# Two attention layers on one core: each tile's adjacency load issued one tile later, between the band stores and the band loads

## The chip, the cores and the metric

The kernel runs on one core of one Trainium2 chip. The metric is the device time of one execution in microseconds, the lower the better. The profile comes from one further execution, and its times count from the start of its span.

## The reference

Two graph attention layers over 2048 nodes of 256 features, a residual and a layer norm, all in float32:

```python
def _layer(x, cooccur, wq, bq, wk, bk, wv, bv, scale):
    q = x @ wq.T + bq
    k = x @ wk.T + bk
    v = x @ wv.T + bv
    att = jax.nn.softmax(jnp.einsum('ac,bc->ab', q, k) * scale, axis=-1)
    att = att + cooccur
    return jax.nn.relu(att @ v)
...
h = _layer(x, adj, wq0, bq0, wk0, bk0, wv0, bv0, scale) + (x @ wres.T + bres)
h = _layer(h, adj, wq1, bq1, wk1, bk1, wv1, bv1, scale) + h
out = _layernorm(x + h, axis=-1)
```

`adj` is 2048 x 2048 float32, 16.8 MB, and each layer reads all of it.

## The kernel before

The rows of attention are cut into 16 tiles of 128 per layer, numbered n = 0 to 31 over both layers. Four tiles are a group, for which queries are made (TensorE L960) and results kept together. Float32 is kept as a rounded high part and a low part, so that one product is three matrix products. Nothing schedules the work: each engine's function writes its instructions in a fixed order by hand, with semaphores between engines.

For one tile: TensorE makes four chunks of scores in PSUM (L990). VectorE finds the row maximum (L648 to L658), ScalarE does the softmax's exponential (`softmax(n)`, L437), VectorE inverts the sum (L663) and combines (`combine(n)`, L678): probabilities times the inverse sum plus the adjacency rows, chunk by chunk into `mix`, in the place of the adjacency rows. The result must be transposed for the product with v. VectorE transposes blocks of 32 x 32 only, so the bands of 32 rows are first moved between partitions. ScalarE copies the bands that stay (`copy_own(n)`, L446), and the others go over DRAM: SP stores them from `mix` to `band_scratch` (six DMAs, L228), waits for these (`bounced`), and loads them into `bands` (six DMAs, L233). Stores and loads of one tile are 0.79 MB each. Then `turn_tile(n)` (VectorE L705) transposes `bands` into `turned`; VectorE comes to it one tile later, behind `combine(n+1)`. From `turned`, ScalarE makes the high parts of blocks in `ring` (L428), GpSimd the low parts (L310; in some blocks VectorE, L711), and TensorE multiplies them with v (`mix_block`, L1010). The first mix blocks of a group come five tiles after its first scores.

The last tile of each layer (15 and 31; `by_copies` is false) takes another way. ScalarE reorders its adjacency rows whole into `bands` (`order_adj(n)`, L460), ahead of `softmax(n)` on the same engine. VectorE combines into `probs` (L672), and TensorE transposes the result (`turn_last`, L1041).

The adjacency rows of a tile are 1.05 MB, in four DMAs of 256 KB (`load_adj(n)`, L218), into slot n % 2 of `mix`. `load_adj(n+2)` may go once the stores of tile n have landed and ScalarE has copied its bands (`own_copied`). Nearly all DMAs are issued by SP, in the order that its function has them. After tile 15 it also loads rows of x, and after tiles 27 and 31 it stores a group's results (`out<-y`, L247), waits for them, and loads the next rows of x into the same place (`y<-x_rows`, L241): `replace_rows`.

Of the kernel before, what the change touches and what calls it, by code (L numbers as in the profile page):

```python
# [24 lines left out]
TILES = N // P  # L25
# [6 lines left out]
BANDS = 4  # L32
BAND = 32
LAYERS = 2
ALL = LAYERS * TILES
SLOTS = 2
# [18 lines left out]
def by_copies(n):  # L55

    return n % TILES != TILES - 1


COPIED = [sum(by_copies(k) for k in range(n + 1)) for n in range(ALL)]  # L60
# [4 lines left out]
def two_layer_attention(nc, x, xT, adj, weights, cols, rows, ident_in, out):  # L65
    with ExitStack() as ctx:
# [3 lines left out]
        def sem(name):  # L70
            return ctx.enter_context(nc.semaphore(name))
# [74 lines left out]
        def rows_of(g):  # L146

            return last_y if g == GROUPS - 1 else y
# [10 lines left out]
        adj_ordered = sem("adj_ordered")  # L159
        adj_loaded = [sem(f"adj_loaded{i}") for i in range(SLOTS)]  # L160
        bounced = [sem(f"bounced{i}") for i in range(CHUNKS)]
        own_copied = sem("own_copied")
# [32 lines left out]
        def band(of, i):  # L195
            return of[i * BAND:(i + 1) * BAND]

        def others(i):

            return [at for at in (slice(0, i), slice(i + 1, BANDS)) if at.start < at.stop]  # L200

        @block.sync
        def _(sp):
            def load_qk(layer, w):
                sp.dma_start(qk_raw[:, layer, w], weights[layer][1 - w].rearrange(weight_view, p=P))\
                    .then_inc(qk_loaded[layer], DMA)

            def load_x(i):
                at = slice(i * BANK, (i + 1) * BANK)
                sp.dma_start(x_raw[:, :, at], xT_parts[i]).then_inc(x_loaded[i], DMA)  # L210

            def load_wv(layer):
                sp.dma_start(wv_raw[layer], weights[layer][2].rearrange(weight_view, p=P))\
                    .then_inc(wv_loaded[layer], DMA)

            def load_adj(n):
                for i in range(BANDS):
                    sp.dma_start(band(mix, i)[:, n % SLOTS], adj_rows[n % TILES, i])\  # L218
                        .then_inc(adj_loaded[n % SLOTS], DMA)

            def spread(n):
                if n >= SLOTS:
                    sp.wait_ge(tile_turned, (n - SLOTS + 1) * GROUP)
                for i in range(CHUNKS):
                    sp.wait_ge(combined, n * CHUNKS + i + 1)
                    for at in others(i):
                        rows_at = slice(at.start * BAND, at.stop * BAND)
                        sp.dma_start(scratch[n % SLOTS, i, rows_at], mix[rows_at, n % SLOTS, i * BANK:(i + 1) * BANK])\  # L228
                            .then_inc(bounced[i], DMA)
                for i in range(CHUNKS):  # L230
                    sp.wait_ge(bounced[i], len(others(i)) * DMA * COPIED[n])
                    for at in others(i):
                        sp.dma_start(band(bands, i)[:, n % SLOTS, at],  # L233
                                     scratch[n % SLOTS, i].rearrange("(b c) n -> c b n", b=BANDS)[:, at])\
                            .then_inc(banded[n % SLOTS], DMA)

            def load_rows(g, pair):
                to = rows_of(g)[:, 2 * pair:2 * pair + 2]
                loaded = last_loaded if g == GROUPS - 1 else row_loaded
                for i in range(BANDS):  # L240
                    sp.dma_start(band(to, i), x_groups[g, i, :, 2 * pair:2 * pair + 2]).then_inc(loaded[pair], DMA)  # L241

            def store(g, pair):
                of = rows_of(g)[:, 2 * pair:2 * pair + 2]
                sp.wait_ge(normed, g * GROUP + 2 * pair + 2)
                for i in range(BANDS):
                    sp.dma_start(out_groups[g, i, :, 2 * pair:2 * pair + 2], band(of, i)).then_inc(stored[pair], DMA)  # L247

            def replace_rows(g):
                for pair in range(2):  # L250
                    store(g, pair)
                for pair in range(2):
                    sp.wait_ge(stored[pair], BANDS * DMA * (g + 1))
                    load_rows(g + 1, pair)

            load_qk(0, 0)
            load_x(0)
            load_x(1)
            load_x(2)
            load_x(3)  # L260
            sp.dma_start(wres_raw, weights[0][3].rearrange(weight_view, p=P)).then_inc(wres_loaded, DMA)
            load_wv(0)
            load_adj(0)
            load_qk(1, 0)
            load_qk(1, 1)
            load_wv(1)
            load_adj(1)
            for n in range(ALL):
                if by_copies(n):
                    spread(n)  # L270
                    sp.wait_ge(own_copied, COPIED[n] * BANDS)
                else:
                    sp.wait_ge(adj_ordered, n // TILES + 1)
                if n + SLOTS < ALL:
                    load_adj(n + SLOTS)
                if n == TILES - 1:
                    sp.wait_ge(bv_made, 1)
                    for pair in range(2):
                        load_rows(0, pair)
                if n == TILES + 2 * GROUP + 3:  # L280
                    replace_rows(0)
                if n == TILES + 3 * GROUP + 3:
                    replace_rows(1)
                    for pair in range(2):
                        load_rows(GROUPS - 1, pair)
            for pair in range(2):
                store(GROUPS - 2, pair)
            store(GROUPS - 1, 0)
            for pair in range(2):
                sp.wait_ge(stored[pair], BANDS * DMA * GROUPS)  # L290
# [943 lines left out]
```

## Time and profile before

| | |
|---|---|
| median of 3 runs | 473.61 us (472.79 to 475.95) |
| profiled execution | 473.67 us |
| its span | 471.9 us |
| TensorE busy | 440.6 us, 93% of the span |
| VectorE busy | 353.8 us, 75% |
| ScalarE busy | 257.7 us, 55% |
| GpSimd busy | 159.7 us, 34% |
| moved by DMA | 89.36 MB, mean 189 GB/s |

Busy time is the time in which an engine works on at least one instruction. Waits in a timeline stand in square brackets at the end of a row: how long the engine was idle before it, and which instruction released it.

### The profile page before, as it was taken

To read this page: it belongs to the slowest core of one execution; us is meant where nothing else is said; L and a number is where in the kernel's file an instruction comes from. 1 tells how busy PE (TensorE), PEld (TensorE's weight loads), DVE (VectorE), ACT (ScalarE), POOL (GpSimd) and SP (SyncE) were. 2 spreads that over 40 slices of the span, in tenths; PEclk is the share of its full clock that TensorE was granted. 3 is DMA by queue.
4 is the path that set the end of the run, shared out by engine and by line. 5 is a ranking of instruction groups with operands and counts; after the bars stand their busy time and mean duration, and the time that the engine had idled before them with its cause. 6 is when DMAs were issued, how large, how long until landed. Compare 5 with 4: busy or idle time off the path is not lost.

```text
span 471.9 us, 6279 instructions
## 1 busy us (share of the span) xinstructions
PE 440.6 (93%) x2084; PEld 364.9 (77%) x2084; DVE 353.8 (75%) x630; ACT 257.7 (55%) x400; POOL 159.7 (34%) x140
## 2 busy tenths in 40 slices
PE   7999989999999999998999977799999999988991
PEld 6788778888888888886888866588888888866781
DVE  3656989777588678899437897677799889699754
ACT  5456547576354765664416555466655665373530
POOL 2100001363244444583510000443446344465551
PEclk9999989999999999999999999899999999999997
DMA  8909888888589798893001887888879876985012
GB/s 280 235 28 239 225 242 229 244 236 215 156 227 238 204 232 226 251 217 79 1 0 48 241 237 215 244 248 235 242 236 251 245 185 177 240 241 170 30 33 56
DMA packets 43711, 89.36 MB, mean 189 GB/s; under 512 B 9500, under 2 KB 15520, under 8 KB 39584
## 3 DMA queue, kind: packets, MB, share of 16 engines
q1 hardware_dynamic: 42464, 88.38, 69.2%
q10 hardware_dynamic: 1152, 0.60, 0.5%
q8 instruction: 16, 0.26, 0.3%
q14 instruction: 15, 0.12, 0.1%
q0 software_dynamic: 64, 0.00, 0.0%
HBM read 63.25 MB, written 25.69 MB: 188 GB/s over the span
## 4 chain that ended last, share of the span: by engine, by line
PE 59%; DVE 15%; DMA 8%; ACT 6%; SPq 5%; issue 3%; POOL 2%; POOLq 0%; DVEq 0%; ACTq 0%
PE psum L1010 27%; PE psum L990 24%; DVE chunk_max L648 4%; PE psum L960 4%; DMA band_scratch<-mix 3%; DVE mix L678 3%; ACT probs L437 3%; PE psum L970 2%; ACT bands L446 2%; DMA turned<-x_columns 2%; POOL ring L310 2%; DVE turned L705 2%; DMA mix<-adj 1%; SPq L233 1%; PE psum L1029 1%
## 5 line engine op out<-in xcount | busy, mean ns | idle before, releaser
L310 POOL TENSOR_TENSOR ring<-turned,ring 128x512 fp32r<-128x512 f32 x112 | 146.7, 1338 | 284.1 <-ACT ring L428 284.1
L990 PE MATMUL psum<-x_hl,q_hl 128*128 128x512 f32 x768 | 182.1, 393 | 10.2 <-ACT probs L437 10.0
L1010 PE MATMUL psum<-ring,v_hl 128*128 128x512 f32 x744 | 177.9, 394 | 6.4 <-ACT ring L428 5.4
L990 PEld LDWEIGHTS psum<-x_hl,q_hl 128*128 128x128 f32 x768 | 144.0, 189 | 41.6 <-issue 11.9
L1010 PEld LDWEIGHTS psum<-ring,v_hl 128*128 128x128 f32 x744 | 139.3, 189 | 40.6 <-issue 5.5
L437 ACT ACTIVATE probs<-psum,exp_bias 128x2048 f32<-128x2048 f32 x32 | 63.1, 1971 | 93.7 <-DVE exp_bias L658 93.6
L648 DVE TENSOR_REDUCE chunk_max<-psum 128x1 f32<-128x512 f32 x128 | 81.6, 679 | 13.4 <-PE psum L990 13.2
L428 ACT ACTIVATE ring<-turned 128x512 fp32r<-128x512 f32 x128 | 72.3, 623 | 29.5 <-PE psum L1010 17.6
L446 ACT ACTIVATE bands<-mix 32x512 f32<-32x512 f32 x120 | 75.4, 629 | 23.1 <-DVE mix L678 20.8
L678 DVE SCALAR_TENSOR_TENSOR mix<-probs,inv_sum,mix 128x512 f32<-128x512 f32 x120 | 82.2, 748 | 2.0 <-DMA mix<-adj 1.0
L705 DVE STREAM_TRANSPOSE turned<-bands 128x512 f32<-128x512 f32 x120 | 74.5, 678 | 8.4 <-issue 7.4
L663 DVE RECIPROCAL inv_sum<-row_sum 128x1 f32<-128x1 f32 x32 | 5.0, 155 | 42.7 <-ACT probs L437 42.6
L970 PE MATMUL psum<-wv_hl,x_hl 128*128 128x258 f32 x192 | 28.9, 283 | 0.4 <-ACT row_const L359 0.4
L970 PEld LDWEIGHTS psum<-wv_hl,x_hl 128*128 128x128 f32 x192 | 26.8, 189 | 1.6 <-issue 0.7
L711 DVE TENSOR_TENSOR ring<-turned,ring 128x512 fp32r<-128x512 f32 x16 | 16.0, 1003 | 14.2 <-ACT ring L428 14.2
L960 PE MATMUL psum<-x_hl,m_hl 128*128 128x512 f32 x96 | 23.3, 392 | 0.8 <-DVE m_hl L586 0.8
L405 ACT ACTIVATE q_hl<-psum,q_bias 128x512 fp32r<-128x512 f32 x16 | 10.7, 687 | 23.0 <-PE psum L960 23.0
L960 PEld LDWEIGHTS psum<-x_hl,m_hl 128*128 128x128 f32 x96 | 17.9, 188 | 4.6 <-DVE m_hl L586 1.0
L643 DVE TENSOR_TENSOR v_hl<-psum,v_hl 128x512 fp32r<-128x512 f32 x16 | 10.6, 677 | 7.5 <-ACT v_hl L416 7.5
L725 DVE SCALAR_TENSOR_TENSOR x1T<-psum,x1T 128x512 f32<-128x512 f32 x16 | 10.2, 669 | 7.5 <-PE psum L1010 4.7
L635 DVE SCALAR_TENSOR_TENSOR q_hl<-psum,q_bias,q_hl 128x512 fp32r<-128x512 f32 x16 | 11.2, 736 | 2.3 <-ACT q_hl L405 2.3
L672 DVE SCALAR_TENSOR_TENSOR probs<-probs,inv_sum,bands 128x512 f32<-128x512 f32 x8 | 11.7, 1523 | 0.1
(77 smaller groups left out, 214.8 us busy)
## 6 DMA issues: line engine op xcount, KB each, us to landing
mix<-adj SPq DMA_DIRECT2D x128, 256.0 KB, 5.5
band_scratch<-mix SPq DMA_DIRECT2D x60, 192.0 KB, 4.1
bands<-band_scratch SPq DMA_DIRECT2D x60, 192.0 KB, 2.8
band_scratch<-mix SPq DMA_DIRECT2D x60, 128.0 KB, 3.9
bands<-band_scratch SPq DMA_DIRECT2D x60, 128.0 KB, 2.7
band_scratch<-mix SPq DMA_DIRECT2D x60, 64.0 KB, 3.6
bands<-band_scratch SPq DMA_DIRECT2D x60, 64.0 KB, 2.7
turned<-x_columns SPq DMA_DIRECT2D x4, 512.0 KB, 7.3
```

Of the source, the lines that this page charges most:

```text
L310: pool.tensor_tensor(ring_block(jj, 1), turned_block(jj), ring_block(jj, 0).bitcast(F32), ALU.subtract).then_inc(pool_lo, 1)
L428: nc.scalar.activation(ring_block(jj, 0), turned_block(jj), ACT.Copy).then_inc(mix_hi, 1)
L437: nc.scalar.activation(to, of, ACT.Exp, bias=exp_bias[:, n % 2:n % 2 + 1], scale=1.0, accum_out=row_sum[:, n % 2:n % 2 + 1]).then_inc(expe ...
L446: nc.scalar.activation(band(bands, i)[:, n % SLOTS, i], band(mix, i)[:, n % SLOTS, i * BANK:(i + 1) * BANK], ACT.Copy).then_inc(own_copied, 1)
L648: nc.vector.reduce_max(chunk_max[:, n % 2, c:c + 1], psum[:, c, :], AX.X).then_inc(chunk_maxed, 1)
L678: nc.vector.scalar_tensor_tensor(mix[:, n % SLOTS, at], probs[:, at], inv_sum[:, n % 2:n % 2 + 1], mix[:, n % SLOTS, at], ALU.mult, ALU.ad ...
L705: nc.vector.transpose(piece(gg, k, q).rearrange("p (j i c) -> p j i c", j=QUARTER, i=BANDS), bands[:, n % SLOTS, :, q * P:(q + 1) * P] .re ...
L711: nc.vector.tensor_tensor(ring_block(jj, 1), turned_block(jj), ring_block(jj, 0).bitcast(F32), ALU.subtract).then_inc(dve_lo, 1)
L960: ins = nc.tensor.matmul(pair[:, jc, :], m_hl[:, layer, a, ic, jc * P:(jc + 1) * P], x_hl[:, b, ic, at], start=(i == 0 and ic == 0), stop= ...
L970: ins = nc.tensor.matmul(bank_pair[:, k, 0:WIDE], x_hl[:, a, ic, t * P:(t + 1) * P], wv_hl[:, layer, b, ic, :], start=(i == 0 and ic == 0) ...
L990: ins = nc.tensor.matmul(psum[:, c, :], q_hl[:, gg % 2, a, jc, t * P:(t + 1) * P], x_hl[:, b, jc, c * BANK:(c + 1) * BANK], start=(i == 0 ...
L1010: ins = nc.tensor.matmul(z_ps[:, cc, :], v_hl[:, a, j, cc * P:(cc + 1) * P], ring[:, jj % RING, b], start=(j == 0 and b == 0 and a == 0), ...
```

## The change

`load_adj` leaves the end of a tile's turn on SP and moves into `spread`, between the tile's stores and its loads. There it loads the rows of tile n+1 and not of n+2. The first of them is called in tile 1, the last in tile 30. The wait ahead of it is now for ScalarE's work on tile n-1, whose slot is filled.

```diff
+            def next_adj(n):
+
+                if 1 <= n < ALL - 1:
+                    if by_copies(n - 1):
+                        sp.wait_ge(own_copied, COPIED[n - 1] * BANDS)
+                    else:
+                        sp.wait_ge(adj_ordered, n // TILES)
+                    load_adj(n + 1)
+
             def spread(n):
...
                             .then_inc(bounced[i], DMA)
+                next_adj(n)
                 for i in range(CHUNKS):
                     sp.wait_ge(bounced[i], len(others(i)) * DMA * COPIED[n])
...
             for n in range(ALL):
                 if by_copies(n):
                     spread(n)
-                    sp.wait_ge(own_copied, COPIED[n] * BANDS)
                 else:
-                    sp.wait_ge(adj_ordered, n // TILES + 1)
-                if n + SLOTS < ALL:
-                    load_adj(n + SLOTS)
+                    next_adj(n)
...
                 if n == TILES + 3 * GROUP + 3:
                     replace_rows(1)
+                    sp.wait_ge(own_copied, COPIED[ALL - 1] * BANDS)
                     for pair in range(2):
                         load_rows(GROUPS - 1, pair)
```

The orders of TensorE, VectorE, ScalarE and GpSimd are the same in both. SP's, at the end of layer 0, before: the last store of tile 14, its six band loads, and the adjacency rows of tiles 16 and 17.

```order
L228 DMA band_scratch<-mix 96x512 [waits combined]
L233 DMA bands<-band_scratch 32x3x512 [waits bounced0]
L233 DMA bands<-band_scratch 32x512 [waits bounced1]
L233 DMA bands<-band_scratch 32x2x512
L233 DMA bands<-band_scratch 32x2x512 [waits bounced2]
L233 DMA bands<-band_scratch 32x512
L233 DMA bands<-band_scratch 32x3x512 [waits bounced3]
L218 DMA mix<-adj 32x2048 [waits own_copied]
L218 DMA mix<-adj 32x2048 x3
L218 DMA mix<-adj 32x2048 [waits adj_ordered]
L218 DMA mix<-adj 32x2048 x3
```

The same place now, where the first `mix<-adj` are the rows of tile 15 and the second those of tile 16.

```order
L237 DMA band_scratch<-mix 96x512 [waits combined]
L218 DMA mix<-adj 32x2048 [waits own_copied]
L218 DMA mix<-adj 32x2048 x3
L243 DMA bands<-band_scratch 32x3x512 [waits bounced0]
L243 DMA bands<-band_scratch 32x512 [waits bounced1]
L243 DMA bands<-band_scratch 32x2x512
L243 DMA bands<-band_scratch 32x2x512 [waits bounced2]
L243 DMA bands<-band_scratch 32x512
L243 DMA bands<-band_scratch 32x3x512 [waits bounced3]
L218 DMA mix<-adj 32x2048 [waits own_copied]
L218 DMA mix<-adj 32x2048 x3
```

The adjacency rows of tile 15 moved from behind the band loads of tile 13 to between the stores and the band loads of tile 14; those of tile 17 now follow the stores of tile 16.

SP's order between tiles 27 and 28, before: from the last band load of tile 27 over the adjacency rows of tile 29 and the exchange of result rows to the first store of tile 28.

```order
L233 DMA bands<-band_scratch 32x3x512 [waits bounced3]
L218 DMA mix<-adj 32x2048 [waits own_copied]
L218 DMA mix<-adj 32x2048 x3
L247 DMA out<-y 32x2x256 [waits normed]
L247 DMA out<-y 32x2x256 x3
...
L241 DMA y<-x_rows 32x2x256 [waits stored1]
L241 DMA y<-x_rows 32x2x256 x3
L228 DMA band_scratch<-mix 96x512 [waits combined,tile_turned]
```

Now, down to the adjacency rows of tile 29:

```order
L243 DMA bands<-band_scratch 32x3x512 [waits bounced3]
L257 DMA out<-y 32x2x256 [waits normed]
L257 DMA out<-y 32x2x256 x3
...
L251 DMA y<-x_rows 32x2x256 [waits stored1]
L251 DMA y<-x_rows 32x2x256 x3
L237 DMA band_scratch<-mix 96x512 [waits combined,tile_turned]
...
L237 DMA band_scratch<-mix 96x512 [waits combined]
L218 DMA mix<-adj 32x2048 [waits own_copied]
L218 DMA mix<-adj 32x2048 x3
```

The adjacency rows of tile 29 moved from ahead of the exchange of rows to behind it and behind the stores of tile 28.

## Rows read from the trace of the kernel before

**Rows 1.** The page: the span, and busy time by engine.

```profile
span 471.9 us, 6279 instructions
PE 440.6 (93%) x2084; PEld 364.9 (77%) x2084; DVE 353.8 (75%) x630; ACT 257.7 (55%) x400; POOL 159.7 (34%) x140
```

**Rows 2.** Line L218 over the whole run: who waited for it (us, times).

```profile
  ACT bands L460: 1.8, 1
  DVE mix L678: 1.0, 1
```

**Rows 3.** The chain that ended last, 360 to 372 us (start, us).

```profile
360.93 5.44 PE psum L1010 x24
366.37 2.72 PE psum L960 x12
```

**Rows 4.** Timeline of 30 to 98 us (start, us; idle before it in brackets).

```profile
42.91 2.74 DVE L678 SCALAR_TENSOR_TENSOR mix<-probs,inv_sum,mix 128x512 f32<-128x512 f32 x4
43.69 4.21 SPq L228 DMA_DIRECT2D band_scratch<-mix  x6
...
52.26 2.74 DVE L678 SCALAR_TENSOR_TENSOR mix<-probs,inv_sum,mix 128x512 f32<-128x512 f32 x4
...
73.72 0.48 PE L970 MATMUL psum<-wv_hl,x_hl 128*128 128x258 f32 x2 [0.35 <-ACT row_const L359]
```

**Rows 5.** Line L218 in 96 to 98 us, and its landings in 285.4 to 287.5.

```profile
L218 SPq DMA_DIRECT2D mix<-adj x4: 421/421/427, 96.1 to 97.5; - x4
DMA to landing us min/median/max: 3.5/4.6/5.6
...
DMA to landing us min/median/max: 3.5/5.4/6.3
```

**Rows 6.** Timeline of the last tiles of layer 0.

```profile
162.16 2.74 DVE L678 SCALAR_TENSOR_TENSOR mix<-probs,inv_sum,mix 128x512 f32<-128x512 f32 x4
...
194.91 2.74 DVE L678 SCALAR_TENSOR_TENSOR mix<-probs,inv_sum,mix 128x512 f32<-128x512 f32 x4
...
200.47 1.90 ACT L460 ACTIVATE bands<-mix 128x2048 f32<-128x2048 f32 x1
...
206.05 6.64 POOL L310 TENSOR_TENSOR ring<-turned,ring 128x512 fp32r<-128x512 f32 x4 [1.90 <-ACT ring L428]
```

**Rows 7.** Timeline of the first tiles of layer 1.

```profile
254.29 2.74 DVE L678 SCALAR_TENSOR_TENSOR mix<-probs,inv_sum,mix 128x512 f32<-128x512 f32 x4
...
263.47 2.75 DVE L678 SCALAR_TENSOR_TENSOR mix<-probs,inv_sum,mix 128x512 f32<-128x512 f32 x4
...
293.51 2.74 DVE L678 SCALAR_TENSOR_TENSOR mix<-probs,inv_sum,mix 128x512 f32<-128x512 f32 x4 [0.99 <-DMA mix<-adj]
...
299.39 2.49 DVE L705 STREAM_TRANSPOSE turned<-bands 128x512 f32<-128x512 f32 x4 [3.13 <-issue]
```

**Rows 8.** The same stretch: busy by engine, granted clock, DMA share, GB/s.

```profile
265.00:305.00 40.00, 31.44 (x142) 25.21 (x141) 34.05 (x62) 20.36 (x31) 4.16 (x4) 0.96 0.85 236
```

**Rows 9.** Timeline of tiles 27 to 31.

```profile
379.01 2.74 DVE L678 SCALAR_TENSOR_TENSOR mix<-probs,inv_sum,mix 128x512 f32<-128x512 f32 x4
...
385.88 1.82 SPq L218 DMA_DIRECT2D mix<-adj  x4
387.74 3.81 SPq L247 DMA_DIRECT2D out<-y  x8
...
398.33 3.06 SPq L228 DMA_DIRECT2D band_scratch<-mix  x6
...
400.88 2.74 DVE L678 SCALAR_TENSOR_TENSOR mix<-probs,inv_sum,mix 128x512 f32<-128x512 f32 x4
...
407.93 2.49 DVE L705 STREAM_TRANSPOSE turned<-bands 128x512 f32<-128x512 f32 x4 [4.31 <-issue]
...
423.09 1.92 ACT L460 ACTIVATE bands<-mix 128x2048 f32<-128x2048 f32 x1 [1.80 <-DMA mix<-adj]
```

## The prediction

> **What bounds the kernel now.** I read the page first, for what the span of 471.9 us is made of: TensorE is busy 440.6 us of it, 93% [rows 1]. Any gain has to come out of the other 31 us, and any loss has to put new idle time into TensorE. Next, who ever waited for an adjacency load: two waits in the whole run, 1.8 and 1.0 us [rows 2]. In the steady stretches the chain that ended last runs on TensorE alone: 5.44 us for the 24 matmuls of mixing, as much for the 24 of the scores, and 2.72 us of queries once in four tiles [rows 3]. So the average tile takes (4 x 10.88 + 2.72) / 4 = 11.56 us. What else must fit in that is a matter of latency, and nothing of it shows as a wait before. The change is about just that latency, so the views that decide are the timelines of single tiles.
>
> I name the times of tile n (0 to 31, over both layers): C(n) is the start of the combine on VectorE (L678, in tiles 15 and 31 L672). It reads the adjacency rows of tile n, and its four chunks release the band stores.
>
> **What the change moves.** No DMA is added or dropped, and the orders of TensorE, VectorE, ScalarE and GpSimd are as before. Before, the adjacency rows of tile n+2 are issued after the band loads of tile n, and then have a whole tile until combine n+2. Now the rows of tile n+1 are issued between the stores and the band loads of tile n. They become a chain: combine n, its stores issued, adjacency issued, landed, combine n+1. The added waits cost nothing by themselves: `own_copied` of tile n-1 and `adj_ordered` are ScalarE's work on the tile before, which it does ahead of the softmax that this tile's combine needs. What counts is what is queued behind the stores now.
>
> The price of the chain. First, from C(n) to the end of the stores' issue. In tile 1 the stores start 0.8 us after the combine (42.91, 43.69) and take 4.21 us to issue [rows 4]; since the last store waits for the combine's fourth chunk, and one issue takes about 0.4 us, it cannot end before 2.74 + 0.4 = 3.1 us after the combine's start. That is 3.1 to 5.0 us; I take the middle, 4.0. Second, from the first adjacency issue to the landing of all four: the fourth is issued 1.4 us after the first (96.1 to 97.5), and the slowest lands 5.6 us after its issue in one tile and 6.3 us in another [rows 5]. That is 7.0 to 7.7 us. In these rows the band loads stand ahead in the queue; in the changed kernel only the tail of the stores does, so I take a value near the lower end, 7.1 us. Third, 0.1 us to the combine. The loop is 4.0 + 7.1 + 0.1 = 11.2 us a tile. That is over the 10.88 us of a plain tile and under the average of 11.56 us. So steady stretches lose nothing (a combine that starts 1 us late is caught up at the next queries), but wherever something tighter than the average stood, the load is late next.
>
> The Trainium skill, DMA: Bandwidth & Descriptors, Rules for kernel authors, says to issue a DMA early, compute, and wait for it late. It speaks against this change, and the trace agrees so far as an early issue leaves 2.8 us of waits in a whole run [rows 2].
>
> There are four such places. **The start.** Adjacency 2 was issued at 39.19; now it goes out when the stores of tile 1 have been issued, 43.69 + 4.21 = 47.9 [rows 4], and lands at 55.0. C(2) was 52.26 [rows 4] and becomes 55.1: **+2.8 us**. Behind C(2), ScalarE's and VectorE's work on the second layer's weights runs in order, up to the row constant for which TensorE waits at 73.72 [rows 4], so all of it reaches TensorE, which is full from there on.
>
> **The end of layer 0.** C(11) is 162.16 and C(14) 194.91 [rows 6]: three tiles in 32.75 us, where the loop asks 33.6, so C(14) is 0.9 us late. Adjacency 15 is issued at 195.8 + 4.0 = 199.8 and lands at 206.9. ScalarE's `order_adj(15)` (L460) needs it and began at 200.47 [rows 6]: 6.4 us late. ScalarE runs in order: behind `order_adj` stand the split of x1, the softmax of tile 15, and the hi parts of four mix blocks, for which GpSimd and then TensorE wait (GpSimd's four lo parts start at 206.05, right behind ScalarE [rows 6]). TensorE has just four blocks in hand. **+6.4 us**, since this chain already ended on GpSimd and not on TensorE.
>
> **The start of layer 1.** Four tiles run in C(16) 254.29 to C(20) 293.51, 9.8 us each, the first of them in 9.18 (263.47) [rows 7], since TensorE has no mixing to do there. Now adjacency 17 to 20 hold them to 11.2 each: C(20) is 254.29 + 44.8 = 299.1. But what TensorE waits for is the transpose of tile 19 behind combine 20, and that stood at 299.39, after 3.13 us of idling for the band loads of tile 19 [rows 7]. Now the stores of a tile go out at once. Combine 20 ends at 301.8; the band loads of tile 19 are behind adjacency 20 in the queue, which lands at 299.0, and 0.79 MB at this stretch's 236 GB/s [rows 8] take 3.3 us more, 302.3. So the transpose starts at about 302.0: **+2.6 us**, not 5.6.
>
> **The end of layer 1.** SP's trip for the result rows comes between tiles 27 and 28. Before, adjacency 29 was issued at 385.88 ahead of it, then `out<-y` at 387.74, `y<-x_rows` when that had landed, and the stores of tile 28 only at 398.33 [rows 9]. With the 2.6 us, C(27) is 381.6 for 379.01 [rows 9], adjacency 28 goes out at 385.6, the band loads by 390.1, `out<-y` at 390.2. Ahead of it in the queue are 1.84 MB, 7.8 us at 236 GB/s from 387, so it lands and lets `y<-x_rows` go at about 396.5; the stores of tile 28 are issued from 400.2 to 403.3. Only then goes adjacency 29, landing at 410.4, and combine 29 starts at 410.5, where C(29) was 400.88 [rows 9]: 9.6 us late. C(30) is one loop on, 421.7; adjacency 31 is issued at 425.7 and lands at 432.8. `order_adj(31)`, which started at 423.09 [rows 9], is 9.7 us late, and softmax 31, the hi parts and combine 31 stand behind it as in layer 0. **+9.7 us**, the 2.6 included.
>
> The covers that go: for `order_adj` the whole tile that the early load had; for the rows of `out<-y` the fact that the next adjacency was already out.
>
> **The clock.** Between 265 and 305 us TensorE idles 8.6 us in all and its granted clock averages 0.96 of the upper level, 2.4 GHz [rows 8], some 0.04 x 40 = 1.6 us lost. The new stalls at both layer ends are longer, but the mixing behind each is paced by GpSimd for its first 6.6 us [rows 6]. Between 0 and 3 us, I take **+1**.
>
> The sum: 2.8 + 6.4 + 9.7 + 1.0 = 19.9 us. The profiled execution took 473.67 us, the median of the runs is 473.61: **493.6 us**.
>
> **Rivals.** *The landing stays at its upper row.* With 7.7 us the loop is 11.8, over the average tile. The start costs 3.4. C(14) is 162.16 + 35.4 = 197.6, `order_adj(15)` at 209.3, 8.8 late. Layer 1's start costs 4.9, and C(29), C(30) and `order_adj(31)` slip to 13.8 late in all. With the clock that is 27 us, **501 us**. For it: the two rows of landing lie that far apart. Against it: nothing but stores is ahead of the load now.
>
> *The landing is short.* Of the four loads of one tile the fastest landed 3.5 us after its issue [rows 5]. If the last does, the landing is 1.4 + 3.5 = 4.9 us and the loop 9.0, under even layer 1's first tiles. Then the start costs 0.5 (52.8), layer 0's end 203.8 - 200.47 = 3.3, layer 1's start nothing. At its end adjacency 29 lands at about 406.4, C(30) is 416.9, adjacency 31 lands at 425.8: 2.7 late. **480 us.** Against it: four loads are 1.05 MB, 4.4 us at 236 GB/s, to be put behind the first issue's delay and ahead of the last's landing.
>
> The Trainium skill, DMA: Bandwidth & Descriptors, Anatomy of one DMA, gives one DMA as 2.0 us plus its bytes at 436 GB/s, by which four of 256 KB take an estimated 4.4 us. By that page the time would be near this rival's; the landings of [rows 5] do not agree with it.
>
> *The bands come sooner (not slower).* VectorE idles 3.13 us ahead of the transpose of tile 19 and 4.31 us ahead of that of tile 28 [rows 7, 9], for band loads whose stores stood behind an adjacency load in the queue. Stores now go ahead of it. If adjacency lands before each combine needs it, those 7.4 us come back: **466 us**. It decides where landing takes under 9.2 - 4.0 = 5.2 us everywhere and the trip for the rows does not hold up adjacency 29. The second condition contradicts SP's order as it stands.
>
> **How the numbers follow.** My forecast has 0.62 (489 to 499, from landings of 6.8 to 7.4 us and the clock's 0 to 3); the slow landing 0.20; the short one 0.13; the last 0.05. The range of 8 in 10 takes the forecast, most of the slow rival and the upper part of the short one: 483 to 503. One per cent, 4.7 us, is about what a measurement tells from no change; all cases but the last are beyond it: slower 0.93, same 0.02, faster 0.05.
>
> **What would show it.** Right: `order_adj` (L460 before) waits some 6 us for `mix<-adj` in layer 0 and more in layer 1; combines in the first tiles of layer 1 are 11.2 us apart, each ended by `mix<-adj`; C(29) starts with the landing of adjacency 29, some 17 us after C(28); TensorE idles at both layer ends. Steps would be wrong if the slowest of four loads lands in under 5 us, if tiles 8 to 14 are more than 11.6 us apart on average (the slow rival), or if the clock falls in more than two further places.

## The result, and the profile after

The changed kernel takes 499.78 us (499.13 to 501.34, 4 runs) against 473.25 us for the kernel before beside it: 1.056 times as long, 95% interval 1.0522 to 1.0598, or 26.5 us slower. The forecast was 493.6 us. The profiled execution took 499.38 us, its span is 497.8 us. Lines below the edit stand 8 to 10 lines further down, so L686 is the combine (L678 before), L713 the transpose of bands (L705), L468 `order_adj` (L460), L243 the band loads (L233), L237 the band stores (L228).

The page of the changed kernel, for [rows 1]:

```profile
span 497.8 us, 6278 instructions
PE 453.7 (91%) x2084; PEld 374.6 (75%) x2084; DVE 353.2 (71%) x630; ACT 257.8 (52%) x400; POOL 158.8 (32%) x140
```

TensorE is busy 13.1 us longer for the same matmuls, with a granted clock of 0.956 on average for 0.986 before (2.4 GHz is 1); the mean of one score matmul rose from 393 to 401 ns. The rest of the longer span, 12.8 us, is idling. The clock by fortieths of the span, in tenths, before and now:

```profile
PEclk9999989999999999999999999899999999999997
PEclk9999969999999999979999997899999999798997
```

Who waited for adjacency (L218, whole run), for [rows 2]:

```profile
  DVE mix L686: 23.8, 18
  ACT bands L468: 11.0, 2
```

From two waits to twenty, 34.8 us in all. Now the transfers, from section 6 of the page (KB each, median us from issue to landing). Before, the six band stores landed in 4.1, 3.9 and 3.6 us by size and the band loads in 2.8, 2.7 and 2.7.

```profile
mix<-adj SPq DMA_DIRECT2D x128, 256.0 KB, 4.9
band_scratch<-mix SPq DMA_DIRECT2D x60, 192.0 KB, 2.6
bands<-band_scratch SPq DMA_DIRECT2D x60, 192.0 KB, 5.9
```

The stores gained 1.5 us and the loads lost 3.1: the adjacency rows changed sides, from ahead of the stores to ahead of the loads. Next the timelines that answer to [rows 4, 6, 7 and 9] (start, us; idle before in brackets). The start and the end of layer 0:

```profile
54.84 2.74 DVE L686 SCALAR_TENSOR_TENSOR mix<-probs,inv_sum,mix 128x512 f32<-128x512 f32 x4 [2.44 <-DMA mix<-adj]
...
77.72 0.48 PE L978 MATMUL psum<-wv_hl,x_hl 128*128 128x258 f32 x2 [0.35 <-ACT row_const L367]
...
201.30 2.74 DVE L686 SCALAR_TENSOR_TENSOR mix<-probs,inv_sum,mix 128x512 f32<-128x512 f32 x4 [0.21 <-DMA mix<-adj]
...
205.33 1.85 SPq L218 DMA_DIRECT2D mix<-adj  x4
...
212.47 1.91 ACT L468 ACTIVATE bands<-mix 128x2048 f32<-128x2048 f32 x1 [5.51 <-DMA mix<-adj]
...
217.84 7.61 PE L1018 MATMUL psum<-ring,v_hl 128*128 128x512 f32 x24 [5.46 <-ACT ring L436]
```

Combine 2 waits 2.44 us for its rows, and the stretch of full TensorE begins 4.0 us late (77.72 for 73.72). Adjacency 15 goes out 4.03 us after combine 14 and lands 7.1 us later; ScalarE's reordering waits 5.51 us, and TensorE 5.46 behind it. The first tiles of layer 1 and tiles 28 to 31:

```profile
266.30 2.74 DVE L686 SCALAR_TENSOR_TENSOR mix<-probs,inv_sum,mix 128x512 f32<-128x512 f32 x4
...
278.44 2.74 DVE L686 SCALAR_TENSOR_TENSOR mix<-probs,inv_sum,mix 128x512 f32<-128x512 f32 x4 [2.98 <-DMA mix<-adj]
...
312.66 2.74 DVE L686 SCALAR_TENSOR_TENSOR mix<-probs,inv_sum,mix 128x512 f32<-128x512 f32 x4 [1.99 <-DMA mix<-adj]
...
316.34 2.49 DVE L713 STREAM_TRANSPOSE turned<-bands 128x512 f32<-128x512 f32 x4 [0.94 <-ACT bands L454]
...
396.72 2.74 DVE L686 SCALAR_TENSOR_TENSOR mix<-probs,inv_sum,mix 128x512 f32<-128x512 f32 x4
...
415.91 3.07 SPq L237 DMA_DIRECT2D band_scratch<-mix  x6
419.03 1.85 SPq L218 DMA_DIRECT2D mix<-adj  x4
426.85 2.74 DVE L686 SCALAR_TENSOR_TENSOR mix<-probs,inv_sum,mix 128x512 f32<-128x512 f32 x4 [6.55 <-DMA mix<-adj]
...
449.24 1.91 ACT L468 ACTIVATE bands<-mix 128x2048 f32<-128x2048 f32 x1 [5.51 <-DMA mix<-adj]
```

Four tiles of layer 1 take 46.4 us for 39.2, and combine 29 waits 6.55 us. The reordering of tile 31 stands at 449.24 for 423.09, 26.15 us late, which is about the whole loss (the span grew by 25.9 us).

What I had not foreseen stands in a stretch in which TensorE is full, here at tile 9, VectorE alone:

```profile
142.35 2.74 DVE L686 SCALAR_TENSOR_TENSOR mix<-probs,inv_sum,mix 128x512 f32<-128x512 f32 x4
...
157.53 2.49 DVE L713 STREAM_TRANSPOSE turned<-bands 128x512 f32<-128x512 f32 x4 [1.32 <-issue]
```

These are its combine and its transpose, 15.2 us apart: VectorE waits for the band loads, of which the slowest landed 6.8 us after its issue, while 5.7 was the fastest. Before, the same two stood 13.0 us apart, and nothing was waited for:

```profile
138.32 2.74 DVE L678 SCALAR_TENSOR_TENSOR mix<-probs,inv_sum,mix 128x512 f32<-128x512 f32 x4
...
151.32 2.48 DVE L705 STREAM_TRANSPOSE turned<-bands 128x512 f32<-128x512 f32 x4
```

Where a bracket of a transpose names ScalarE's copy, that was done long before, and the wait was for the other semaphore, of the loads.

### The profile page after: what moved, and what is told of

It is laid out like the page before. It is cut to its first block, busy times and chain, and to the rows that moved or that the text cites. A ratio compares the mean times of both kernels' runs of the same rounds, so it can differ in the third digit from the quotient of the medians.

```text
span 497.8 us, 6278 instructions
## 1 busy us (share of the span) xinstructions
PE 453.7 (91%) x2084; PEld 374.6 (75%) x2084; DVE 353.2 (71%) x630; ACT 257.8 (52%) x400; POOL 158.8 (32%) x140
## 3 DMA queue, kind: packets, MB, share of 16 engines
q1 hardware_dynamic: 42464, 88.38, 73.6%
## 4 chain that ended last, share of the span: by engine, by line
PE 35%; DMA 21%; SPq 17%; DVE 15%; ACT 6%; issue 4%; POOL 0%; POOLq 0%; DVEq 0%; ACTq 0%
PE psum L1018 16%; PE psum L998 11%; DMA bands<-band_scratch 11%; DMA mix<-adj 8%; DVE mix L686 6%; SPq L218 6%; SPq L243 5%; SPq L237 5%; ACT probs L445 3%; PE psum L968 3%; PE psum L978 2%; DVE chunk_max L656 2%; DMA turned<-x_columns 2%; ACT bands L454 2%; DVE probs L680 1%
## 5 line engine op out<-in xcount | busy, mean ns | idle before, releaser
L998 PE MATMUL psum<-x_hl,q_hl 128*128 128x512 f32 x768 | 187.5, 401 | 9.7 <-ACT probs L445 9.5
L1018 PE MATMUL psum<-ring,v_hl 128*128 128x512 f32 x744 | 181.8, 401 | 15.3 <-ACT ring L436 14.2
L1018 PEld LDWEIGHTS psum<-ring,v_hl 128*128 128x128 f32 x744 | 142.6, 194 | 50.4 <-ACT ring L436 13.9
L998 PEld LDWEIGHTS psum<-x_hl,q_hl 128*128 128x128 f32 x768 | 148.0, 194 | 42.5 <-issue 11.4
L686 DVE SCALAR_TENSOR_TENSOR mix<-probs,inv_sum,mix 128x512 f32<-128x512 f32 x120 | 82.2, 747 | 24.2 <-DMA mix<-adj 23.8
L656 DVE TENSOR_REDUCE chunk_max<-psum 128x1 f32<-128x512 f32 x128 | 80.6, 677 | 8.8 <-PE psum L998 8.7
L713 DVE STREAM_TRANSPOSE turned<-bands 128x512 f32<-128x512 f32 x120 | 74.6, 678 | 7.5 <-ACT bands L454 4.8
L978 PEld LDWEIGHTS psum<-wv_hl,x_hl 128*128 128x128 f32 x192 | 26.8, 189 | 1.6 <-issue 0.7
L719 DVE TENSOR_TENSOR ring<-turned,ring 128x512 fp32r<-128x512 f32 x16 | 16.1, 1009 | 14.2 <-ACT ring L436 14.2
L651 DVE TENSOR_TENSOR v_hl<-psum,v_hl 128x512 fp32r<-128x512 f32 x16 | 10.6, 675 | 7.5 <-ACT v_hl L424 7.5
L643 DVE SCALAR_TENSOR_TENSOR q_hl<-psum,q_bias,q_hl 128x512 fp32r<-128x512 f32 x16 | 11.2, 735 | 2.3 <-ACT q_hl L413 2.3
```

The lines of the kernel that those rows point to most:

```text
L656: nc.vector.reduce_max(chunk_max[:, n % 2, c:c + 1], psum[:, c, :], AX.X).then_inc(chunk_maxed, 1)
L686: nc.vector.scalar_tensor_tensor(mix[:, n % SLOTS, at], probs[:, at], inv_sum[:, n % 2:n % 2 + 1], mix[:, n % SLOTS, at], ALU.mult, ALU.ad ...
L713: nc.vector.transpose(piece(gg, k, q).rearrange("p (j i c) -> p j i c", j=QUARTER, i=BANDS), bands[:, n % SLOTS, :, q * P:(q + 1) * P] .re ...
L978: ins = nc.tensor.matmul(bank_pair[:, k, 0:WIDE], x_hl[:, a, ic, t * P:(t + 1) * P], wv_hl[:, layer, b, ic, :], start=(i == 0 and ic == 0) ...
L998: ins = nc.tensor.matmul(psum[:, c, :], q_hl[:, gg % 2, a, jc, t * P:(t + 1) * P], x_hl[:, b, jc, c * BANK:(c + 1) * BANK], start=(i == 0 ...
L1018: ins = nc.tensor.matmul(z_ps[:, cc, :], v_hl[:, a, j, cc * P:(cc + 1) * P], ring[:, jj % RING, b], start=(j == 0 and b == 0 and a == 0), ...
```

## The experiments

`LATE` is the set of tiles whose adjacency rows are issued as in the change (between the stores and the band loads of the tile before); all others go as before. The experiments that name a `LATE` are the kernel before with this edit; the others give their own. All but the kernel before with half the bytes have the changed kernel's last wait for `own_copied` too.

```diff
+                if n + 1 in LATE:      # in spread(n), behind the stores
+                    (wait for own_copied or adj_ordered of tile n-1)
+                    load_adj(n + 1)
...
-                if n + SLOTS < ALL:
+                if n + SLOTS < ALL and n + SLOTS not in LATE:
                     load_adj(n + SLOTS)
```

The kernel before beside them took 476.11 us (first four), 475.59 us (second four) and 475.63 us (last four), so I go by ratios; 1% is 4.7 us.

**`LATE = (15, 31)`.** 

> Only the adjacency rows of tiles 15 and 31 are issued late, as in the changed kernel; all others as before. Theory 1 (a late load costs what the reordering behind it is late, at both layer ends): layer 0, 194.9 + 4.0 + 7.1 = 206.0 against 200.5 is 5.5 us; layer 1, issue at 421.1, landing 428.2 against 423.1, is 5.1 us; 484.3 us in all. Theory 2 (what costs is that band loads stand behind an adjacency load in the queue, in the 28 other tiles): 473 to 476 us.

Measured 485.24 us, ratio 1.0196 (1.0133 to 1.0258), 9.3 us. In the timeline `order_adj(15)` starts at 207.05 for 200.47, 6.6 us late where 5.5 were forecast; combine 14 was itself 0.5 late:

```profile
195.43 2.74 DVE L687 SCALAR_TENSOR_TENSOR mix<-probs,inv_sum,mix 128x512 f32<-128x512 f32 x4
...
199.47 1.85 SPq L219 DMA_DIRECT2D mix<-adj  x4
...
207.05 1.91 ACT L469 ACTIVATE bands<-mix 128x2048 f32<-128x2048 f32 x1 [5.96 <-DMA mix<-adj]
```

The issue comes 4.0 us after the combine, as forecast, and the reordering 7.6 us behind it, where the landing was put at 7.1. The loss is near theory 1's 10.6 us, which lies inside the interval; theory 2 asked for no loss.

**`LATE = (29,)`.** 

> Only the adjacency rows of tile 29 are issued late, behind the exchange of result rows. Without them ahead, the exchange goes some 4 us sooner, the rows of tile 29 land at about 404.5 and combine 29 is 3.7 us late, but the transpose of tile 28 stands where it did. Theory 1 as in the prediction's sum: the lateness reaches the end only where tile 31 is late too, so 0 to 1 us here, 473.5 to 474.5 us. If each late combine costs its own lateness: 477.3 us.

Measured 474.04 us, ratio 0.9965 (0.9934 to 0.9996): no loss, at most a small gain. Combine 29 waits 3.95 us and starts 3.1 us late, for 3.7 expected, and little of it is left a tile later:

```profile
403.93 2.74 DVE L687 SCALAR_TENSOR_TENSOR mix<-probs,inv_sum,mix 128x512 f32<-128x512 f32 x4 [3.95 <-DMA mix<-adj]
...
416.51 2.74 DVE L687 SCALAR_TENSOR_TENSOR mix<-probs,inv_sum,mix 128x512 f32<-128x512 f32 x4
```

Combine 30 is 0.9 us behind its time before (415.62). The transpose of tile 28 stands behind combine 29 on VectorE. It had waited for its bands until 407.93 before and does so here until 408.82, so the late combine hides in that wait. That explains this case; whether a late combine 29 costs more in the changed kernel, where the stores of tile 28 are late too, it does not tell.

**`LATE = (17, 18, 19, 20)`.** 

> Only the adjacency rows of tiles 17 to 20 are issued late. Theory 1 with the size that the changed kernel's trace shows: the transpose of tile 19 comes 5.0 us late, 478.6 us; with the prediction's own 2.6 us, 476.2 us. If the lateness of combine 20 were what counts: 7.1 us, 480.7 us.

Measured 480.75 us, ratio 1.0108 (1.0056 to 1.0159), 5.1 us, theory 1 with the size from the changed kernel's trace. The prediction's 2.6 us was too low: the transpose of tile 19 starts at 304.22 in this trace for 299.39, 4.8 us late. The interval, 2.7 to 7.5 us, leaves room for the third forecast, 7.1 us, the lateness of combine 20. The trace does not bear it out: combine 20 is 7.1 us late (300.60 for 293.51), but combine 21 only 4.8 (312.50 for 307.67).

```profile
300.60 2.74 DVE L687 SCALAR_TENSOR_TENSOR mix<-probs,inv_sum,mix 128x512 f32<-128x512 f32 x4 [1.87 <-DMA mix<-adj]
304.22 2.49 DVE L714 STREAM_TRANSPOSE turned<-bands 128x512 f32<-128x512 f32 x4 [0.88 <-ACT bands L455]
```

**All of the change but tiles 15, 16 and 31.** 

> The changed kernel with the adjacency rows of tiles 15, 16 and 31 issued as before. Theory 1: layer 0's end loses only what combine 14 is late, 6.4 us instead of 12.0, and the last softmax waits for its scores instead of its reordering, some 4.4 us sooner: 489.8 us. Theory 2: 498 to 500 us, since the band loads stand as in the changed kernel.

Measured 494.46 us, ratio 1.0406 (1.0336 to 1.0477). That is 7.3 us less than the changed kernel's 1.056, where theory 1 said 10 and theory 2 said 0 to 2. The ends count, and most of the loss is elsewhere. Theory 1's 10 us was too much, in part because `order_adj(15)` still waits 2.4 us for rows that were issued early: they stand right behind the late rows of tile 14 and the band loads of tile 13.

**`LATE = (2,)`.** 

> Only the adjacency rows of tile 2 are issued late. Combine 2 is 2.6 to 2.8 us late and TensorE's full stretch begins that much later: 476.3 us. If TensorE's longer idling also keeps its clock at the lower level for longer, as in the changed kernel (10.2 us instead of 3.4 from 61 us on), 477.3 us.

Measured 477.67 us, ratio 1.0062 (1.0036 to 1.0088), 2.9 us. The combine waits 3.2 us. The clock falls for longer too: between 60 and 75 us it averages 0.66 here and 0.89 before, and combine 5 is 5.0 us late in this trace where combine 2 is 3.6. The runs' 2.9 us do not settle whether the clock's share reaches the end.

```profile
60.00:75.00 15.00, 13.08 (x48) 11.36 (x49) 12.07 (x24) 6.13 (x11) 0.00 (x0) 0.66 0.87 250
```

**`LATE` = 6 to 14 and 22 to 28.** 

> Only the adjacency rows of tiles 6 to 14 and 22 to 28 are issued late, the stretches in which TensorE is full. By the prediction the loop of 11.2 us is under the average tile and nothing is lost but 0 to 1 us: 473.3 to 474.3 us. By the changed kernel's trace, in which the band loads land some 15 us after their combine and VectorE waits for them, 2.4 us in layer 0 and 0.8 in layer 1: 476.5 us.

Measured 485.9 us, ratio 1.0236 (1.0173 to 1.0298), 11.2 us. Both sizes were far too low: full stretches do lose time. Its waits (us in total, times, longest us):

```profile
DVE turned L714 <- issue: 11.5, 5, 5.1
DVE mix L687 <- DMA mix<-adj: 8.6, 9, 1.9
...
DVE turned L714 <- ACT bands L455: 6.2, 9, 2.2
```

All 8.6 us of waiting for adjacency lie inside the two stretches. Of the 17.7 us for bands only 6.0 do; 4.2 and 5.1 us are the transposes of tiles 19 and 28, which had waited 3.13 and 4.31 before, and 2.2 us that of tile 3. So inside the stretches VectorE waits for both, and a run that gives each its share is missing. Band loads land 5.6 to 5.7 us after issue, for 2.7 to 2.8.

The 11.2 us are not all lost in the stretches either. By lateness against the trace of the kernel before, the first stretch loses 3.5 us up to combine 14 (198.43 for 194.91) and the second 2.0 (combine 21 is 6.0 late, combine 28 8.0), 5.5 us in all. The other 6.7 come at their ends, where this edit puts two adjacency loads into one turn of SP, a late one and the next early one. `order_adj(15)` waits 2.40 us for its rows and stands 6.0 us late. In tile 27's turn adjacency 28 goes at 390.23 and adjacency 29 at 394.92, and the exchange of result rows and the stores of tile 28 (409.85 for 398.33) follow these; `order_adj(31)` stands 12.2 us late.

```profile
390.23 1.84 SPq L219 DMA_DIRECT2D mix<-adj  x4
...
394.92 1.82 SPq L219 DMA_DIRECT2D mix<-adj  x4
...
409.85 4.02 SPq L229 DMA_DIRECT2D band_scratch<-mix  x6
```

The changed kernel has neither double turn.

**The late load behind the band loads** (kernel before, `load_adj(n + 2)` at the end of tile n replaced by `load_adj(n + 1)` with the change's waits). 

> The adjacency rows of tile n+1 are issued in tile n as in the changed kernel, but behind its band loads. Theory 1: the loop of combine, stores, band loads, adjacency, landing is 6.9 + 7.2 = 14.1 us a tile and holds every tile; with the ends about 87 us more than before, 561 us. Theory 2 (band loads behind adjacency are what costs): the band loads are ahead again, so under 500 us.

Measured 589.57 us, ratio 1.241 (1.2343 to 1.2477), 114 us. The direction and the mechanism are theory 1's, the time is 28 us over its 561; the loop is 14.8 us here and not 14.1, since the load takes 7.8 us behind band loads, close to the upper of the two rows of landing.

```profile
150.13 2.74 DVE L681 SCALAR_TENSOR_TENSOR mix<-probs,inv_sum,mix 128x512 f32<-128x512 f32 x4
...
157.02 1.82 SPq L219 DMA_DIRECT2D mix<-adj  x4
164.93 2.74 DVE L681 SCALAR_TENSOR_TENSOR mix<-probs,inv_sum,mix 128x512 f32<-128x512 f32 x4 [3.29 <-DMA mix<-adj]
```

Given a late load, the change put it in the better of two places. Here nothing stands behind adjacency that did not before, so lateness alone can do this harm.

**An early load between stores and band loads** (all of `bounced` and `own_copied` of tile n awaited, then `load_adj(n + 2)`, then the band loads). 

> The adjacency rows of tile n+2 are issued in tile n, a whole tile early as before, but between its stores (once these have landed) and its band loads. No combine waits for adjacency. Theory 1: band loads land some 16 us after their combine, two tiles then take about 23.9 us instead of 23.1, and the layer ends are not touched: 478 to 484 us. Theory 2: the whole loss of the changed kernel, 495 to 500 us.

Measured 516.73 us, ratio 1.0861 (1.0818 to 1.0905), 41 us. Nobody waits for adjacency in this trace, and the loss is greater than the changed kernel's. So theory 1's 4 to 10 us were far too low, and theory 2's idea is right though its number is not: band loads that come late cost much without any late adjacency. They come later here than in the changed kernel. SP waits until the tile's stores have landed and only then issues adjacency, so the band loads of tile 9 go 4.2 us after the stores' issue has ended, for 1.9 in the changed kernel and 0.05 before. The 41 us are the price of that wait and of the place together, and no bound for the changed kernel's share. Waits, and tile 9 and its transpose:

```profile
DVE turned L710 <- issue: 39.2, 12, 8.9
```

```profile
148.17 2.74 DVE L683 SCALAR_TENSOR_TENSOR mix<-probs,inv_sum,mix 128x512 f32<-128x512 f32 x4
...
165.20 2.49 DVE L710 STREAM_TRANSPOSE turned<-bands 128x512 f32<-128x512 f32 x4 [2.00 <-ACT bands L451]
...
174.20 2.74 DVE L683 SCALAR_TENSOR_TENSOR mix<-probs,inv_sum,mix 128x512 f32<-128x512 f32 x4
```

The transpose of tile 9 starts 17.0 us after its combine. It stands ahead of tile 11's maxima on VectorE, and combine 11 follows 9.0 us after it. That is a loop over two tiles, 26.0 us here, where TensorE needs 2 x 11.56.

**Half the bytes of adjacency**, in the kernel before and in the changed one (from tile 2 on only columns 0 to 1023 are loaded; the other half of the combine adds what the slot held):

```diff
-                    sp.dma_start(band(mix, i)[:, n % SLOTS], adj_rows[n % TILES, i])\
+                    sp.dma_start(band(mix, i)[:, n % SLOTS, 0:(N if n < SLOTS else N // 2)],
+                                 adj_rows[n % TILES, i, :, 0:(N if n < SLOTS else N // 2)])\
```

> The kernel before, but from tile 2 on only columns 0 to 1023 of the adjacency rows are loaded (half the bytes; the other half of the combine adds what the slot held). Band stores and loads stand behind less: the two idles of VectorE ahead of the transposes of tiles 19 and 28, 3.1 and 4.3 us, shrink. 467 to 472 us.

> The changed kernel with half of the adjacency rows' bytes from tile 2 on (columns 0 to 1023; the rest of the combine adds what the slot held). Theory: the landing takes about 4.9 us, the loop 9.0, and band loads land some 13 us after their combine, so only the start (0.5), the end of layer 0 (3.3) and the end of layer 1 (2.7) stay: 6 to 7 us more than the kernel before with half the bytes. Rival (it is the number of issues and waits on SP between combine and combine, whatever the bytes): 20 to 26 us more.

The kernel before takes 468.16 us (ratio 0.9849, 0.9813 to 0.9884), the changed one 476.9 (1.0029, 0.9999 to 1.0059). The difference fell from 26.5 to 8.7 us (6 to 7 expected, 20 to 26 by the rival), with issues, waits and order unchanged. So with half the bytes in the queue two thirds of the loss are gone. It does not tell the late landing of adjacency from that of the bands, as half the bytes shorten both. The changed kernel's waits with half of them (three for adjacency on VectorE instead of eighteen):

```profile
ACT bands L469 <- DMA mix<-adj: 6.4, 2, 3.6
DVE mix L687 <- DMA mix<-adj: 4.2, 3, 3.0
DVE turned L714 <- ACT bands L455: 1.0, 2, 0.6
```

**The exchange of result rows cut in two.** `y<-x_rows` after tile 27 moves from behind `out<-y` to behind the band stores of tile 28, once on the kernel before and once on the changed one.

```diff
             def replace_rows(g):
                 for pair in range(2):
                     store(g, pair)
+                if g:
+                    new_rows(g)
+
+            def new_rows(g):
                 for pair in range(2):
...
                             .then_inc(bounced[i], DMA)
+                if n == TILES + 3 * GROUP:
+                    new_rows(0)
```

> The kernel before, with the exchange of result rows after tile 27 cut in two: the stores out<-y stay where they are, the loads y<-x_rows move between the band stores and the band loads of tile 28. SP no longer waits for out<-y with the stores of tile 28 behind it, so these go some 7 us sooner. Theory: VectorE's 4.31 us of idling ahead of the transpose of tile 28 go, and combine 29, 30 and the end with them by 1 to 4 us: 469.5 to 472.5 us. Rival: the rows of x come later than VectorE's addition needs them at 398.5, and nothing is won: 473 to 475 us.

> The changed kernel with the same cut of the exchange. The stores of tile 28 go out 7 us sooner, then eight loads of rows (3.7 us), and the adjacency rows of tile 29 at about 415.8 instead of 419.0. If the exchange of rows is the cover that the late adjacency 29 lost, the end comes 3 us sooner: 496.6 us. If the end is set by the loop of tiles 29 to 31 alone: 499.8 us.

On the kernel before: 471.73 us, ratio 0.9916 (0.9887 to 0.9944), 4.0 us faster, and faster than both kernels. The stores of tile 28 go out at 391.02 for 398.33, and the transpose waits 1.31 us for 4.31:

```profile
404.38 2.49 DVE L720 STREAM_TRANSPOSE turned<-bands 128x512 f32<-128x512 f32 x4 [1.31 <-ACT bands L461]
```

On the changed kernel: 499.47 us, ratio 1.051 (1.0472 to 1.0547); the intervals of 1.056 and 1.051 overlap, so the runs do not settle whether it won the 3 us or nothing. The trace shows where they go: the stores of tile 28 go out at 412.11, and combine 29 comes 26.8 us after combine 27 for 30.1, the 3 us sooner. But the band loads of tile 28, at 420.88, are still behind adjacency 29 (419.02), and the tiles after it give most of it back: combine 31 is 55.5 us after combine 27, for 56.6.

```profile
412.11 3.08 SPq L229 DMA_DIRECT2D band_scratch<-mix  x6
415.24 3.74 SPq L250 DMA_DIRECT2D y<-x_rows  x8
419.02 1.81 SPq L219 DMA_DIRECT2D mix<-adj  x4
420.88 2.77 SPq L242 DMA_DIRECT2D bands<-band_scratch  x6
```

Up to tile 27 this kernel is the changed one, and its trace is 2.5 us behind that of the changed one by then; single traces differ by that much.

## Why the prediction was right, and where its sum was off

The direction, the four places and the chain of late adjacency loads held. The time came out 6.2 us over the forecast, inside the range of 483 to 503 but just outside the 489 to 499 that the forecast's own case allowed. One step of the argument was false, and two terms, the start and the first tiles of layer 1, were too small.

The sum, term by term (its 6.4 split at combine 14, its 9.7 at the transpose of tile 19), beside the lateness that each part of the changed kernel's trace adds against the trace before, in us:

| Part, up to | Forecast | Changed kernel |
|---|---|---|
| the start, to combine 9 | 2.8 | 4.0 |
| full stretch of layer 0, to combine 14 | 0.9 | 2.4 |
| end of layer 0, to `order_adj(15)` | 5.5 | 5.6 |
| start of layer 1, to the transpose of tile 19 | 2.6 | 5.0 |
| full stretch of layer 1, to combine 28 | 0 | 1.8 |
| exchange and end, to `order_adj(31)` | 7.1 | 7.4 |
| the clock | 1.0 | in the others |
| sum | 19.9 | 26.2 |

Both layer ends came within 0.3 us, and the surplus is in the start, the first tiles of layer 1 and the full stretches.

**The adjacency loop: right in size.** I had 4.0 us from combine to issue, 7.1 to the landing, 11.2 in all. In the changed trace tile 14 shows 4.03 and 7.1, and in layer 1 the combines stand 11.0 to 12.2 us apart. The rival of a slow landing (7.7 us) came near in time, 501, by the wrong cause; a landing of about 5 us appears only with half the bytes. The 2.0 us plus bytes at 436 GB/s of the Trainium skill (DMA: Bandwidth & Descriptors, Anatomy of one DMA) are a fit for one DMA issued by GpSimd. SP issued four in a row here, and they took 7.1 us where the estimate by that fit was 4.4.

**"Steady stretches lose nothing": wrong.** I set the loop of 11.2 us against the average of 11.56 and looked at adjacency alone. But tiles in a full stretch are not alike: before, combine 10 came 10.34 us after combine 9 and combine 14 as much after combine 13, and with the loop of 11.2 such combines wait for adjacency (0.64 us at combine 10). The catching up that I counted on meets the other thing that the change does to every tile, band loads behind 1.05 MB, which I priced only at tile 19. They land 14.3 to 15.5 us after their combine, where VectorE had come to their transpose 13.0 us after it in tile 9 and between 13.0 and 14.2 in most. From combine 9 to 14 the lateness grows from 4.0 to 6.4 us, and from combine 21 to 28 by 1.8. A sign that the prediction had named for a wrong step came up too: from combine 8 to combine 14 the tiles are 11.75 us apart on average, over its 11.6, for 11.35 before. It had laid this to a slow landing, and the landing was not slow. How the loss divides between waits for adjacency and waits for bands stays open.

**The start: 2.8 forecast.** 2.6 us at combine 2, and 4.0 by combine 5. Between 60 and 75 us the clock averages 0.66 of the upper level, 2.4 GHz, for 0.89 before, so it is at the lower level, 1.2 GHz, over more of this stretch; that this makes the other 1.4 us is likely and not shown. The single change gave 2.9.

**The end of layer 0** held. Alone, both ends cost 9.3 us.

**The start of layer 1: 2.6 forecast, 5.0 in the trace**, 5.1 by the single change. The mis-sized terms are two. The larger is the stores' issue: I had 4.0 us from combine to adjacency in each of four tiles, but in two of them the stores took over 4 us to issue, so combine 20 was 1.6 us later than forecast. And the bands came 3.7 us behind it, where I had them 3.3 us behind adjacency.

**The end of layer 1** held but for what came before it: 7.4 us for 7.1. The single change of adjacency 29 cost nothing, which agrees with the lateness reaching the end by way of tile 31.

**The clock: 1 forecast.** It fell in the places named and in two more (the sixth digit, 62 to 75 us, and the 35th, 423 to 436). How much of TensorE's 13.1 us of longer busy time was on the path is not settled; no run holds the clock and changes the rest.

**Not slower:** excluded. The stores did go earlier and the two idles of 3.13 and 4.31 us are gone as such, but the band loads lost twice what the stores gained.

By single changes the losses are 9.3 (15, 31), -1.7 (29), 5.1 (17 to 20), 2.9 (2) and 11.2 (6 to 14, 22 to 28), 26.8 us together for 26.5 measured. The agreement is luck: tiles 3 to 5, 21 and 30 are in none, the terms overlap, and of the 11.2 us the changed kernel has only the 4.2 of its full stretches.

The Trainium skill (DMA: Bandwidth & Descriptors, Rules for kernel authors) has it that a DMA is to be issued early and waited for late. The runs agree: 34.8 us of waits instead of 2.8 in the changed kernel, and 114 us more where adjacency stays behind the band loads and only goes a tile later. They also show that early is not enough, as adjacency issued a tile early but ahead of the band loads cost 41 us.

## What to carry to other kernels

When a transfer is moved on a shared queue, price two things for every tile: when it lands itself, and how much later everything behind it lands. Both must be set against the latest start of the instruction that waits, in the tightest pair of tiles and not the average one. A queue that waits for a round trip (`out<-y` and back) should have the next tile's urgent stores ahead of that wait: that alone won 0.8% here.

## What the runs showed of the hardware

SP's transfers were served in the order of issue: band loads behind adjacency land 5.9 us after issue for 2.8, with half the adjacency bytes 3.5. In the DMA packets of the changed kernel's trace, the band loads of tile 9 are issued from 148.26 us, and their first packet starts at 151.77; adjacency's run from 147.50 to 152.66.

The same bytes took more of the 16 DMA engines' time in another order: 73.6% of 497.8 us is 366 us, for 69.2% of 471.9, 327 us. I had taken the service time of a transfer as fixed, and it grew by an eighth.

```profile
q1 hardware_dynamic: 42464, 88.38, 73.6%
```

Adjacency issued early but between stores and band loads gives 360 us (70.0% of 514.4), and issued late but behind the band loads 338 (57.6% of 586.5). So the time goes with the place between stores and loads more than with the lateness. Almost all of the growth is in packets of 2 KB, the size of the bands' (0.106 us on average before, 0.132 in the changed kernel); those of 8 KB, adjacency, stayed at 0.55. Why is open.
